# High halves one pair closer, the residual add split by banks, and loads that wait for an older store

## The chip, the cores and the metric

The kernel runs on one core of a Trainium2 chip. The metric is the device time of one execution in microseconds; the median of several runs is compared. TensorE does the matmuls and writes to PSUM (eight banks of 512 float32 columns on 128 partitions), VectorE and ScalarE work element by element, GpSimd (POOL) too but without PSUM, and SyncE (SP) issues nearly all DMAs here. Each engine runs its own queue in order; they meet only at semaphores.

## What is computed

x is 128 batches x 64 channels x 1024 times, float32. Two layers are added to it, each with a residual:

```python
# layer 0, per batch b: W and b_ chosen by session id; channels past the count masked
h = gelu(einsum('bct,bch->bht', xm, W[session_ids]) + b_)     # 64 -> 128
x = x + (einsum('bht,hs->bst', h, W2) + b2) * (t < seq_lens)  # 128 -> 64
# layer 1, per channel: causal convolution over time with a kernel K[h, 0:1024] made of 64 complex modes
K = 2 * Re(einsum('hn,hnl->hl', Ct, exp(dtA * l)))
y = irfft(rfft(x, 2048) * rfft(K, 2048))[:1024] + x * D
x = x + y * (t < length)
```

With the inputs given all seq_lens are at least 1024, so layer 0 takes the branch without a mask.

## The kernel before, in words

**Stage 1 (layer 0)** works on pairs of batches: 64 pairs, 8 to a step, 8 steps. A pair is 128 rows (2 batches x 64 channels) of 1024 times in one of NX = 8 slots of the tile xt. For pair p:

- SP loads x into the slot (load_x, L313) and copies the second batch's session weights from an SBUF table (load_w, L333). The order is written by hand in stage1_step: wait for the residual add of pair p, store the result to the scratch tensor x1_dram in two DMAs (store_x1, L318), wait until the store of the pair before has landed, load x and weights of pair p + 7 into that slot. Once a step SP loads table offsets into registers (offsets, at L325).
- x is split into two float16 parts. The high half (split_hi) is made by ScalarE (L721), and in odd pairs from step 5 (SHARE_STEP) on by VectorE (L902); it is made three pairs ahead (AHEAD + 1). The low half (split_lo, L912) is VectorE's, two pairs ahead.
- hidden (L1101, L1103) multiplies both parts by the weights: 12 matmuls, two at a time in halves of the array. ScalarE applies Gelu to both batches (L736), batch 1 first, which frees the single pair of banks that the next hidden needs.
- output (L1113) multiplies by W2 in float32 into mlp_banks, banks 6 and 7, of which there is one set. TensorE's order is hidden(p), output(p - 1), hidden(p + 1), ...
- add_mlp (L920) on VectorE adds mlp_banks, the bias and x in place over all 1024 columns, and counts x1_ready by one. output of the next pair waits for it.

Between these, GpSimd makes the tables for the convolution kernel. At step 5 TensorE multiplies the kernel's first 256 values (kernel_products, L1122), SP bounces them through DRAM (turn_kernel, L372 and L374); after step 6 they are stored in DRAM as two float16 parts (store_kernel, L381, L382), from which each channel loads a Toeplitz table (load_toeplitz, L387). The first four of these loads stand in the last step.

**Stage 2 (layer 1)** works channel by channel, 64 of them. SP loads a channel of x1_dram (128 batches x 1024), TensorE transposes it (turn, L1159), multiplies it by tables (L1184, L1189, L1207, L1216), ScalarE and VectorE split and scale, VectorE selects by length with the mask made at L1019, SP stores the output. It begins when the last pair is done: to begin sooner, channels 0 and 1 (EARLY = 2) are not loaded whole, but their rows of older pairs with load_rows (L392) and those of the last two pairs by an SBUF copy from the pair's slot (copy_rows, L396). The semaphore c_loaded[h] counts four such transfers.

The compiler does not reorder the queues; what stands in each engine's function is its order.

## Time and profile before

| | us |
|---|---|
| median of 3 runs | 624.38 (623.34 to 625.44) |
| the profiled execution | 622.38 |
| its span, first to last instruction | 620.5 |
| TensorE busy | 579.8 (93%) |
| VectorE busy | 436.9 (70%) |
| ScalarE busy | 402.6 (65%) |
| GpSimd busy | 443.9 (72%) |
| stage 1, to the end of the last residual add | 256.6 |
| first transpose of stage 2 | 264.5 |

The profile is of one execution, and its times count from the span's start. A row of a timeline gives start, duration, engine, line of the kernel, operation, output <- inputs, shape and, in brackets, how long the engine had been idle and who released it. The chain of waits is followed back from the last instruction. A busy share is an average over both stages, which have different limits.

### The profile page before, as it was taken

Reading aid. Unit: us, or ns where it says so; the run is one execution under the profiler, and the core shown is the slowest. Engines: PE = TensorE matmul, PEld = TensorE weight load, DVE = VectorE, ACT = ScalarE, POOL = GpSimd, SP = SyncE. Lnnn points to the kernel's source line nnn. Section 1 sums busy time; section 2 is a strip of 40 time slices with the busy share of each in tenths; the row PEclk is TensorE's granted clock in tenths of the full one; section 3 lists DMA queues with packets and bytes.
Section 4 is the critical chain, followed back from the end, with each engine's and each line's share of the span. In section 5 each row is a group of like instructions: output and inputs, shape, how many; then the busy total and the mean of one; then the engine's idle time right before and its main releaser. Section 6 shows DMA issues by size and latency. Waiting matters only on the chain.

```text
span 620.5 us, 17218 instructions
## 1 busy us (share of the span) xinstructions
PE 579.8 (93%) x5744; PEld 411.1 (66%) x5745; DVE 436.9 (70%) x745; ACT 402.6 (65%) x703; POOL 443.9 (72%) x550
## 2 busy tenths in 40 slices
PE   6987999999898988389999999999999999999996
PEld 4222333332432322189999999999999999999995
DVE  5575778877687877347777777777777777777774
ACT  4898999898676777145555566655555665555553
POOL 3828999999989000228888888888888888888880
PEclk9998999999999999879999999999999999999999
DMA  6796989998979997765787788887777887777743
GB/s 183 230 303 202 310 286 318 286 320 286 295 202 309 295 312 204 240 239 176 212 222 214 216 226 227 221 219 208 219 207 223 223 224 224 212 212 214 217 127 137
DMA packets 63387, 145.83 MB, mean 235 GB/s; under 512 B 9323, under 2 KB 30582, under 8 KB 63350
## 3 DMA queue, kind: packets, MB, share of 16 engines
q1 hardware_dynamic: 62806, 145.10, 78.2%
q8 instruction: 20, 0.33, 0.2%
q10 hardware_dynamic: 544, 0.27, 0.2%
q14 instruction: 17, 0.14, 0.1%
HBM read 75.93 MB, written 67.27 MB: 231 GB/s over the span
## 4 chain that ended last, share of the span: by engine, by line
PE 65%; DMA 17%; SPq 10%; issue 3%; DVE 2%; ACT 2%; ACTq 0%; DVEq 0%
PE psum L1207 20%; DMA x_scratch<-xt 12%; PE psum L1184 11%; PE psum L1216 10%; PE psum L1159 9%; PE psum L1113 5%; PE psum L1189 3%; SPq L318 3%; PE psum L1101 3%; SPq L333 3%; PE psum L1166 2%; DMA xt<-in_x_dram 2%; SPq L313 2%; DVE xt L920 1%; SPq L325 1%
## 5 line engine op out<-in xcount | busy, mean ns | idle before, releaser
L1207 PE MATMUL psum<-toep,xs 128*128 128x256 f16 (+1 forms) x1536 | 158.8, 246 | 0.0
L736 ACT ACTIVATE hid<-psum,bias_all 128x1024 f32<-128x1024 f32 x128 | 135.5, 1109 | 30.0 <-PE psum L1103 29.9
L788 ACT ACTIVATE state<-psum 128x128 f16<-128x128 f32 x192 | 53.3, 278 | 144.3 <-PE psum L1184 128.7
L1207 PEld LDWEIGHTS psum<-toep,xs 128*128 128x128 f16 x1536 | 131.9, 98 | 10.5
L1113 PE MATMUL psum<-hid,w_sb 128*64 128x512 f32 x512 | 125.3, 607 | 8.6 <-DVE xt L920 4.3
L920 DVE SCALAR_TENSOR_TENSOR xt<-psum,b_col,xt 128x1024 f32<-128x1024 f32 x64 | 82.1, 1283 | 64.1 <-PE psum L1113 64.0
L959 DVE SCALAR_TENSOR_TENSOR xs<-psum,xs 128x512 f16<-128x512 f32 x128 | 88.5, 691 | 53.7 <-ACT xs L777 53.7
L486 POOL TENSOR_TENSOR gen<-far_u,near_c 128x512 f32 (+2 forms) x66 | 69.2, 1048 | 61.7 <-issue 56.8
L1101 PE MATMUL psum<-xs,w_tab 64*128 64x512 f16 x384 | 97.0, 387 | 12.6 <-ACT hid L736 12.3
L1184 PE MATMUL psum<-xs,in_tab 128*128 128x128 f16 x1152 | 96.3, 220 | 1.0 <-DVE xs L959 0.7
L1103 PE MATMUL psum<-xs,w_second 64*128 64x512 f16 x384 | 97.0, 388 | 0.0
L990 DVE COPY_PREDICATED xt<-iota_t,psum 128x512 f32<-128x512 int32 x128 | 94.4, 739 | 1.5 <-ACT psum L794 1.5
L1101 PEld LDWEIGHTS psum<-xs,w_tab 64*128 x384 | 31.8, 95 | 95.6 <-issue 67.3
L980 DVE SCALAR_TENSOR_TENSOR state<-psum,state 128x128 f16<-128x128 f32 x192 | 54.7, 285 | 53.0 <-ACT state L788 52.9
L912 DVE SCALAR_TENSOR_TENSOR xs<-xt,channel_scale,xs 128x1024 f16<-128x1024 f32 x64 | 91.4, 1428 | 0.3 <-issue 0.3
L487 POOL TENSOR_TENSOR gen<-gen,gen_t 128x512 f32<-128x512 f32 (+1 forms) x66 | 85.0, 1289 | 5.0
L1159 PE MATMUL psum<-ident,xt 128*128 128x128 f32 x512 | 78.8, 278 | 7.5 <-DMA xt<-xt 7.5
L1113 PEld LDWEIGHTS psum<-hid,w_sb 128*64 128x64 f32 x512 | 36.2, 138 | 73.1 <-issue 69.7
L486 POOL TENSOR_TENSOR turn_tab<-turn_hl,ident 128x256 f16<-128x256 f16 x64 | 39.3, 614 | 59.9 <-PE psum L1216 59.9
L777 ACT ACTIVATE xs<-psum 128x512 f16<-128x512 f32 x128 | 75.6, 590 | 9.8 <-PE psum L1159 9.8
L1184 PEld LDWEIGHTS psum<-xs,in_tab 128*128 128x128 f16 x1152 | 75.5, 98 | 3.0 <-issue 1.6
L794 ACT ACTIVATE psum<-psum 128x512 f32<-128x512 f32 x128 | 75.7, 592 | 1.7 <-PE psum L1216 1.7
(155 smaller groups left out, 767.1 us busy)
## 6 DMA issues: line engine op xcount, KB each, us to landing
xt<-in_x_dram SPq DMA_DIRECT2D x64, 512.0 KB, 5.2
x_scratch<-xt SPq DMA_DIRECT2D x128, 256.0 KB, 4.0
out_dram<-xt SPq DMA_DIRECT2D x64, 512.0 KB, 3.0
xt<-x_scratch SPq DMA_DIRECT2D x62, 512.0 KB, 5.3
toep<-k_halves SPq DMA_DIRECT2D x64, 128.0 KB, 6.0
w_second<-w_tab SPq DMA_DIRECT2D x64, 32.0 KB, 4.8
xt<-x_scratch SPq DMA_DIRECT2D x2, 448.0 KB
ws_raw<-in_L_cond_W_sess_dram ACTq DMA_DIRECT2D x1, 256.0 KB, 4.0
```

What stands on the lines that cost most here:

```text
L486: mul = lambda o, a, b: nc.gpsimd.tensor_tensor(o, a, b, ALU.mult)
L736: nc.scalar.activation(hid[:, s % 2, j, :], flat(hid_banks(s, j)), ACT.Gelu, bias=bias_all[:, bass.ds(2 * p + j, 1)], scale=UNSCALE).then_ ...
L912: V.scalar_tensor_tensor(out=xs[:, s % NS, 1, :], in0=xt[:, s, :], scalar=channel_scale[:, bass.ds(p, 1)], in1=xs[:, s % NS, 0, :], op0=AL ...
L920: V.scalar_tensor_tensor(out=xt[:, s, :], in0=flat(mlp_banks), scalar=b2_col[:, 0:1], in1=xt[:, s, :], op0=ALU.add, op1=ALU.add).then_inc( ...
L959: V.scalar_tensor_tensor(out=u_lo[:, s % 2, blocks, :].rearrange("p k b -> p (k b)"), in0=turn_bank(q), scalar=SCALE, in1=u_hi[:, s % 2, b ...
L990: V.copy_predicated(xt[:, s % NX, cols], mask[:, cols].bitcast(I32), backwards).then_inc(out_ready, 1)
L1101: M(hid_banks(s, 0)[:, bank, :], w_flat[:, bass.ds(at[s] + weight * HID, HID)], xs[0:H, s % NS, half, cols], start=n == 0, stop=n == 2)
L1103: ins = M(hid_banks(s, 1)[:, bank, :], w_second[H:P, s, weight, :], xs[H:P, s % NS, half, cols], start=n == 0, stop=n == 2)
L1113: ins = M(mlp_banks[j * H:(j + 1) * H, bank, :], w2_sb[:], hid[:, s % 2, j, bank * HALF:(bank + 1) * HALF], start=True, stop=True)
L1159: ins = nc.tensor.transpose(turn_bank(q)[:, b * P:(b + 1) * P], xt[:, s, k * P:(k + 1) * P], ident[:])
L1184: ins = M(state_bank(c), in_tab[:, s % 2, table, b, :], u_halves[half][:, s % 2, PER * c + b, :], start=b == 0 and n == 0, stop=c == 0 and ...
L1207: M(y[:, 0:CHUNK - b * P], u_halves[u][:, s % 2, PER * c + b, :], toep[:, s % NT, half, b * P:CHUNK], start=c % 2 == 0 and b == 0 and n == ...
```

## The change

- parts_of(h): channels 0 and 1 are put together of six transfers, channel 2 of two, the others of one.
- split_hi is made two pairs ahead on both engines; VectorE makes high before low.
- add_mlp without mask makes two adds, one for each bank of mlp_banks, each waiting for its own count of o_ready; o_ready and x1_ready count two a pair. output waits for the earlier add bank by bank.
- SP loads pair p + 6 after the store of pair p - 2 has landed.
- store_kernel stands at s = 2 of step 6 and the first four load_toeplitz at s = 4 to 7 of that step, behind the wait for the stored kernel; before, they were behind step 6 and in the last step.
- In the last step the rows of the last four pairs of channels 0 and 1 are copied (pairs 60 and 61 at s = 5, 62 and 63 each before its own store), the rows before them are loaded at s = 6. Channel 2's first rows are loaded at s = 7, its last 16 after all stores.
- VectorE makes the length mask behind the first splits of stage 2 in place of ahead of them.

```diff
--- before.py
+++ after.py
@@ -289,6 +289,10 @@
         CSTEPS = H // NX
         EARLY = 2
 
+        def parts_of(h):
+
+            return 6 if h < EARLY else 2 if h == EARLY else 1
+
         def by_dve(i, s):
 
             return (not isinstance(i, int) or i >= SHARE_STEP) and s % 2 == 1
@@ -335,36 +339,45 @@
 
             def stage1_step(i, first, last, midway=None):
                 if not first:
-                    at = offsets(i * NX + NX - 1, 1 if last else NX)
+                    at = offsets(i * NX + NX - 2, 2 if last else NX)
                 else:
-                    at = offsets(NX, NX - 1)
-                    at = (0, *at)
+                    at = offsets(NX, NX - 2)
+                    at = (0, 0, *at)
                 for s in range(NX):
                     if midway and s == 2:
                         midway()
                     p = i * NX + s
-                    sp.wait_ge(x1_ready, p + 1)
-                    if last and s == NX - 1:
+                    sp.wait_ge(x1_ready, 2 * p + 2)
+                    if last and s >= NX - 2:
                         for h in range(EARLY):
-                            copy_rows(h, PAIRS - 1, s)
+                            copy_rows(h, p, s)
                     store_x1(p, s)
-                    if not (last and s > 0):
-                        nxt = (s + NX - 1) % NX
-                        if not (first and s == 0):
-                            sp.wait_ge(x1_stored[nxt], 32 * (i + (1 if s > 0 else 0)))
-                            load_x(p + NX - 1, nxt)
-                            load_w(nxt, at[s])
-                    if last and 0 < s <= NT:
-                        load_toeplitz(s - 1, s - 1)
+                    if not (last and s >= 2) and not (first and s < 2):
+                        nxt = (s + NX - 2) % NX
+                        sp.wait_ge(x1_stored[nxt], 32 * (i + (1 if s >= 2 else 0)))
+                        load_x(p + NX - 2, nxt)
+                        load_w(nxt, at[s])
                     if last and 3 <= s < 3 + EARLY:
                         sp.wait_ge(x1_stored[s - 3], 32 * STEPS)
                         load_rows(s - 3, 0, 2 * (PAIRS - NX))
+                    if last and s == NX - 3:
+                        for n in (NX - 4, NX - 3):
+                            for h in range(EARLY):
+                                copy_rows(h, i * NX + n, n)
                     if last and s == NX - 2:
-                        for n in range(EARLY, s):
+                        for n in range(EARLY, NX - 4):
                             sp.wait_ge(x1_stored[n], 32 * STEPS)
                         for h in range(EARLY):
-                            load_rows(h, 2 * (PAIRS - NX), 2 * (PAIRS - 2))
-                            copy_rows(h, PAIRS - 2, s)
+                            load_rows(h, 2 * (PAIRS - NX), 2 * (PAIRS - 4))
+                    if last and s == NX - 1:
+                        load_rows(EARLY, 0, 2 * (PAIRS - NX))
+                    if not last and not first and isinstance(i, int) and i == SPLIT_STEP:
+                        if s == 2:
+                            store_kernel()
+                        if s >= NX - NT:
+                            if s == NX - NT:
+                                sp.wait_ge(s_kstored, 64)
+                            load_toeplitz(s + NT - NX, s + NT - NX)
 
             def turn_kernel():
 
@@ -421,10 +434,8 @@
             stage1_step(K_STEP, False, False, midway=turn_kernel)
             for i in range(K_STEP + 1, SPLIT_STEP + 1):
                 stage1_step(i, False, False)
-            store_kernel()
             for i in range(SPLIT_STEP + 1, STEPS - 1):
                 stage1_step(i, False, False)
-            sp.wait_ge(s_kstored, 64)
             stage1_step(STEPS - 1, False, True)
 
 
@@ -448,10 +459,11 @@
 
             for s in range(NX):
                 sp.wait_ge(x1_stored[s], 32 * STEPS)
-            for s in range(EARLY, NX):
-                if s == NX - 2:
+            load_rows(EARLY, 2 * (PAIRS - NX), 2 * PAIRS)
+            for s in range(EARLY + 1, NX):
+                if s == NX - 4:
                     for h in range(EARLY):
-                        sp.wait_ge(c_loaded[h], 64)
+                        sp.wait_ge(c_loaded[h], 16 * parts_of(h))
                 load_channel(s, s)
             stage2_step(0, True, False)
             with sp.Fori(1, CSTEPS - 1) as i:
@@ -730,7 +742,7 @@
                     p = i * NX + s
                     act.wait_ge(h_ready, p + 1)
                     if not (first and s < 2):
-                        act.wait_ge(o_ready, p - 1)
+                        act.wait_ge(o_ready, 2 * p - 2)
                     for j in (1, 0):
                         act.sem_inc(act_passed, 1)
                         nc.scalar.activation(hid[:, s % 2, j, :], flat(hid_banks(s, j)), ACT.Gelu,
@@ -738,7 +750,7 @@
                                              scale=UNSCALE).then_inc(gelu_done, 1)
                         if with_kernel and s == 0 and j == 1:
                             evacuate_kernel()
-                    over, slot = divmod(s + AHEAD + 1, NX)
+                    over, slot = divmod(s + AHEAD, NX)
                     if not (last and over) and not by_dve(i + over, slot):
                         split_hi(i + over, slot, first and not over)
 
@@ -748,7 +760,7 @@
             act.wait_ge(s_wraw, 16)
             nc.scalar.activation(w_tab[:, :, 0, :], ws_raw[:], ACT.Copy, scale=SCALE).then_inc(s_whi, 1)
             act.wait_ge(s_scale, 1)
-            for s in range(AHEAD + 1):
+            for s in range(AHEAD):
                 split_hi(0, s, True)
             act.wait_ge(s_bias, 1)
             step(0, True, False)
@@ -915,29 +927,31 @@
 
             def add_mlp(i, s, masked):
                 p = i * NX + s
-                dve.wait_ge(o_ready, p + 1)
                 if not masked:
-                    V.scalar_tensor_tensor(out=xt[:, s, :], in0=flat(mlp_banks), scalar=b2_col[:, 0:1],
-                                           in1=xt[:, s, :], op0=ALU.add, op1=ALU.add).then_inc(x1_ready, 1)
+                    for half in range(2):
+                        cols = slice(half * HALF, (half + 1) * HALF)
+                        dve.wait_ge(o_ready, 2 * p + half + 1)
+                        V.scalar_tensor_tensor(out=xt[:, s, cols], in0=mlp_banks[:, half, :], scalar=b2_col[:, 0:1],
+                                               in1=xt[:, s, cols], op0=ALU.add, op1=ALU.add).then_inc(x1_ready, 1)
                     return
+                dve.wait_ge(o_ready, 2 * p + 2)
                 if not (isinstance(p, int) and p == 0):
-                    dve.wait_ge(x1_ready, p)
+                    dve.wait_ge(x1_ready, 2 * p)
                 dve.sem_inc(dve_passed, 1)
                 V.tensor_scalar(tmp[:], flat(mlp_banks), b2_col[:, 0:1], None, ALU.add).then_inc(tmp_done, 1)
                 dve.wait_ge(tmp_done, 2 * p + 1)
                 V.scalar_tensor_tensor(out=tmp[:], in0=iota_t[:], scalar=seq_pair[:, bass.ds(p, 1)],
                                        in1=tmp[:], op0=ALU.is_lt, op1=ALU.mult).then_inc(tmp_done, 1)
                 dve.wait_ge(tmp_done, 2 * p + 2)
-                V.tensor_tensor(xt[:, s, :], xt[:, s, :], tmp[:], ALU.add).then_inc(x1_ready, 1)
+                V.tensor_tensor(xt[:, s, :], xt[:, s, :], tmp[:], ALU.add).then_inc(x1_ready, 2)
 
             def step(i, last, masked):
                 for s in range(NX):
                     over, slot = divmod(s + AHEAD, NX)
                     if not (last and over):
+                        if by_dve(i + over, slot):
+                            split_hi(i + over, slot)
                         split_lo(i + over, slot)
-                    over, slot = divmod(s + AHEAD + 1, NX)
-                    if not (last and over) and by_dve(i + over, slot):
-                        split_hi(i + over, slot)
                     add_mlp(i, s, masked)
 
             def stage1(masked):
@@ -1015,13 +1029,13 @@
 
                 dve.wait_ge(s_lens, 16)
                 link(V.tensor_copy(len_f[:], len_i[:]))
-                dve.wait_ge(x1_ready, PAIRS)
-                V.tensor_scalar(mask, iota_t[:], len_f[:, 0:1], None, ALU.is_lt).then_inc(mask_ready, 1)
-                dve.wait_ge(mask_ready, 1)
+                dve.wait_ge(x1_ready, 2 * PAIRS)
                 split_in(0, 0)
                 split_out(0, 0)
                 split_u(0, 0, 0)
                 split_u(0, 0, 1)
+                V.tensor_scalar(mask, iota_t[:], len_f[:, 0:1], None, ALU.is_lt).then_inc(mask_ready, 1)
+                dve.wait_ge(mask_ready, 1)
                 step2(0, True, False)
                 with dve.Fori(1, CSTEPS - 1) as i:
                     step2(i, False, False)
@@ -1106,18 +1120,18 @@
 
             def output(p, s, first):
                 pe.wait_ge(gelu_done, 2 * p + 2)
-                if not first:
-                    pe.wait_ge(x1_ready, p)
                 for bank in range(2):
+                    if not first:
+                        pe.wait_ge(x1_ready, 2 * p - 1 + bank)
                     for j in range(2):
                         ins = M(mlp_banks[j * H:(j + 1) * H, bank, :], w2_sb[:],
                                 hid[:, s % 2, j, bank * HALF:(bank + 1) * HALF], start=True, stop=True)
-                ins.then_inc(o_ready, 1)
+                    ins.then_inc(o_ready, 1)
 
             def kernel_products():
 
                 pe.wait_ge(s_gmat, 1)
-                pe.wait_ge(x1_ready, K_STEP * NX - 1)
+                pe.wait_ge(x1_ready, 2 * (K_STEP * NX - 1))
                 for h in range(H):
                     ins = M(kpsum[:, h, :], far_u[:, h, 0, :], emat[:, h, :], start=True, stop=True)
                 ins.then_inc(s_kmm, 1)
@@ -1151,7 +1165,7 @@
             def turn(i, s, q, first):
                 h = i * NX + s
                 if q == 0:
-                    pe.wait_ge(c_loaded[s], 16 * (i + (4 if s < EARLY else 1)))
+                    pe.wait_ge(c_loaded[s], 16 * (i + parts_of(s)))
                 if not (first and s == 0):
                     pe.wait_ge(u_split, 2 * h - 1 + q)
                 for b in range(NB // 2):
@@ -1237,7 +1251,7 @@
                     for c in range(1, CHUNKS):
                         carried(i, s, c)
 
-            pe.wait_ge(x1_ready, PAIRS)
+            pe.wait_ge(x1_ready, 2 * PAIRS)
             turn_gen(0, 0)
             turn(0, 0, 0, True)
             turn(0, 0, 1, True)
```

## Rows read from the trace of the kernel before

**Rows 1.** Chain that ended last: start us, us, what it was.
```profile
253.89 6.71 DMA x_scratch<-xt
...
262.75 1.75 DMA xt<-xt
...
264.54 1.13 PE psum L1159 x4
...
597.72 0.99 PE psum L1207 x12
...
603.13 0.99 PE psum L1207 x12
```

**Rows 2.** Timeline of VectorE: start, duration, line, [idle before <- releaser].
```profile
54.92 1.28 DVE L920 SCALAR_TENSOR_TENSOR xt<-psum,b_col,xt 128x1024 f32<-128x1024 f32 x1 [6.12 <-PE psum L1113]
...
159.08 1.28 DVE L920 SCALAR_TENSOR_TENSOR xt<-psum,b_col,xt 128x1024 f32<-128x1024 f32 x1 [0.43 <-PE psum L1113]
...
166.95 1.28 DVE L920 SCALAR_TENSOR_TENSOR xt<-psum,b_col,xt 128x1024 f32<-128x1024 f32 x1 [5.25 <-PE psum L1113]
...
188.91 2.30 DVE L912 SCALAR_TENSOR_TENSOR xs<-xt,channel_scale,xs 128x1024 f16<-128x1024 f32 x1
...
197.66 1.27 DVE L912 SCALAR_TENSOR_TENSOR xs<-xt,channel_scale,xs 128x1024 f16<-128x1024 f32 x1
...
255.30 1.28 DVE L920 SCALAR_TENSOR_TENSOR xt<-psum,b_col,xt 128x1024 f32<-128x1024 f32 x1 [2.12 <-PE psum L1113]
```

**Rows 3.** Timeline of an undisturbed pair, residual add and next output matmuls.
```profile
88.98 1.28 DVE L920 SCALAR_TENSOR_TENSOR xt<-psum,b_col,xt 128x1024 f32<-128x1024 f32 x1 [0.63 <-PE psum L1113]
...
90.41 1.94 PE L1113 MATMUL psum<-hid,w_sb 128*64 128x512 f32 x8
```

**Rows 4.** Timeline of TensorE, output matmuls of the last pair.
```profile
253.32 1.94 PE L1113 MATMUL psum<-hid,w_sb 128*64 128x512 f32 x8 [1.47 <-DVE xt L920]
```

**Rows 5.** Timeline of TensorE and ScalarE behind a late load.
```profile
195.14 1.15 ACT L721 ACTIVATE xs<-xt,channel_scale 128x1024 f16<-128x1024 f32 x1 [3.78 <-DMA xt<-in_x_dram]
...
197.42 0.38 PE L1101 MATMUL psum<-xs,w_tab 64*128 64x512 f16 x1 [1.80 <-ACT hid L736]
...
198.82 1.94 PE L1113 MATMUL psum<-hid,w_sb 128*64 128x512 f32 x8
...
199.05 2.12 ACT L736 ACTIVATE hid<-psum,bias_all 128x1024 f32<-128x1024 f32 x2 [0.76 <-PE psum L1103]
...
200.69 0.39 PE L1101 MATMUL psum<-xs,w_tab 64*128 64x512 f16 x1
```

**Rows 6.** Waits of SP's queue, 0 to 265 us: us in total, times, longest.
```profile
SPq L313 <- DMA x_scratch<-xt: 21.9, 35, 1.4
...
SPq L325 <- DMA k_halves<-zeros: 2.1, 1, 2.1
```

**Rows 7.** Timeline of SP, DMA issues: start, duration.
```profile
114.47 1.15 SPq L318 DMA_DIRECT2D x_scratch<-xt  x2
...
120.69 1.14 SPq L318 DMA_DIRECT2D x_scratch<-xt  x2
...
139.58 0.91 SPq L333 DMA_DIRECT2D w_second<-w_tab  x1
...
143.08 1.16 SPq L318 DMA_DIRECT2D x_scratch<-xt  x2
...
185.12 1.25 SPq L318 DMA_DIRECT2D x_scratch<-xt  x2
...
239.35 0.59 SPq L313 DMA_DIRECT2D xt<-in_x_dram  x1
```

**Rows 8.** The page, DMA issues: count, KB, median us to landing.
```profile
xt<-in_x_dram SPq DMA_DIRECT2D x64, 512.0 KB, 5.2
```

**Rows 9.** Two stretches: busy us of each engine, granted clock, DMA share, GB/s.
```profile
55.00:160.00 105.00, 101.28 (x610) 33.34 (x608) 83.87 (x62) 93.36 (x89) 102.36 (x124) 1.00 0.91 294
256.50:264.50 8.00, 0.44 (x2) 0.20 (x2) 1.65 (x5) 0.38 (x1) 3.36 (x3) 0.64 0.51 197
```


## The prediction

> **What bounds the kernel now.** I read the page's time slices first, then the chain of waits, then the timelines of the engines it names. The chain falls into two stages. From 264.5 us on it is TensorE alone, one channel every 5.41 us [rows 1]; nothing in the change touches that loop, so stage 2 is worth only what its start is worth. Stage 1 ends with the 64th residual add at 255.30 and its 1.28 us [rows 2], and the first transpose of stage 2 starts at 264.54 [rows 1], so 8.0 us lie between the two.
>
> Inside stage 1 the slices of the page show TensorE nearly always busy, but it is not its work that sets the pace. A residual add starts at 88.98 and the next output matmuls at 90.41, 1.43 later [rows 3]; outputs start at 253.32 and their add at 255.30, 1.98 later [rows 2, 4]: 3.41 us in all, which is the step of the undisturbed pairs, a closed loop through the one pair of PSUM banks that both use. The proof is the last pair, which has no hidden layer in front of its outputs and still comes no sooner: TensorE idles 1.47 us for the add [rows 4]. Where a load came late instead, hidden starts at 197.42, outputs at 198.82, next hidden at 200.69 [rows 5]: 1.40 + 1.87 = 3.27 us is what TensorE alone needs. 0.14 us a pair is hidden behind the add.
>
> The second bound is SP. It waits 21.9 us in 35 places for the store of the pair before, ahead of a load [rows 6]. That makes it late, and then loads are late. From 54.92 to 159.08 are 30 intervals, 104.2 us, 1.9 more than 30 x 3.41; from 166.95 to 255.30 are 24, 88.35 us, 6.5 more [rows 2]. Other gaps of stage 1 are the trigonometric tables (ahead of 54.92) and the kernel products (159.08 to 166.95).
>
> **Residual add by banks.** Each add becomes two of half the columns. Half an add costs about 0.69 us (half of 1.28 is 0.64, the rest is a second start; bounds 0.64 and 0.75), so VectorE gets 0.1 us more in a pair in which it idles 0.63 [rows 3]. Bank 0 is added while bank 1 is computed; bank 1's half ends 0.75 us after the outputs, and the hidden matmuls of 1.40 cover it. The loop through the banks is open, the add is off the path, and TensorE is next at 3.27. The last add ends 0.6 us earlier for its halving. A second wait in the middle of the outputs has only matmuls behind it and is met by then.
>
> **High halves two ahead.** The work is the same, one pair later. New is a chain without slack from a third buffer: hidden to Gelu 1.63 (197.42 to 199.05 [rows 5]), the two Gelus 2.0 to the next instruction, high half 1.15 [rows 5], low half 1.27 [rows 2], 0.2 of hand-overs: 6.3 us for two pairs, 3.13 a pair, below 3.27. I cost it at nothing while the low half stays under 1.55 us; with GpSimd busy it has taken up to 2.30 [rows 2], so I put 0.5 us on the middle stretch. In odd pairs of the last steps VectorE makes high and low back to back, then two half adds, about 3.3 us against 3.27; the even ones have 0.75 less. Nothing again.
>
> **Loads wait for the store two back.** All of the 21.9 us of waits go, since a store has had a further pair to land. A load now is issued six pairs ahead and is needed by the high half two pairs ahead, so its time to land is as before. SP's own work remains: two pairs in 6.22 us, 3.11 each, and 2.35 us a step for the register loads (140.49 to 143.08 less the usual 0.25) [rows 7]: 27.2 us for eight, 3.40 a pair. That is slower than TensorE's 3.27, but SP may fall behind. Counted from hidden matmul p, its add ends at 4.67 + 1.98 + 0.65 = 7.3 and the high half of p+6 is due at 4 x 3.27 + 1.63 + 2.0 = 16.7; of these 9.4 us the stores' issue takes 1.4 and the landing 5.2 [rows 8], which leaves 2.8. Over 30 pairs SP loses 3.9, of which 2.8 are swallowed: 98.1 + 1.1 + 0.5 = 99.7 us in place of 104.2, **4.5 off**. Its ends are 98.1 (6.1 off) and SP's pace for all, 102.0 (2.2 off). The first eight pairs give 7 x 0.14 = **1.0**, the two gaps 0.15 each and the first three pairs after the second 0.4, together **0.7**.
>
> **The last 24 pairs.** SP's stall for the bounced kernel stays where it is, ahead of the store of pair 42. Table loads move from the last step into the step before, behind the storing of the kernel, and so ahead of the last x loads. Follow SP from the store of pair 42 (185.12) to the load of pair 63 (239.35): 54.2 us [rows 7]. New in this stretch are one more pair (the lead is six), 3.1, and four table loads at 0.8 (estimate, from the 0.91 of a table copy [rows 7]), 3.2. Gone are about eight store waits of 0.63 (21.9 / 35), 5, and the wait of 2.1 for the stored kernel [rows 6], now two pairs later and met. That is 53.4. Pair 42's store comes 6.2 earlier (4.5 + 1.0 + 0.7), at 178.9; so the last load is issued at 232.3, lands at 237.5; high and low half 2.1 and 0.1, hidden 1.40, outputs of pair 62 and 63 with little between, 2 x 1.94 + 0.6, half an add 0.7: 246.3, in place of 256.6. TensorE's pace alone would give about 240, so this stretch is still bound by SP and its loads, and the moved table loads are the reason that it gains no more. **10.3 off** up to here, 4.1 of it in the last 24 pairs.
>
> **Between the stages.** Now SP, in the issue of pair 62, waits for the last stores (6.71 us to land), then issues six transfers, of which the copy lands 1.75 later [rows 1]. After the change only the copies of pair 63 follow the last add: rows up to pair 59 are in before, 60 to 62 are copied earlier. SP is 1.5 us late there (extra copies and row loads, 3.3 to 3.5 a pair), the issue takes 0.7, landing 1.75 at an empty queue [rows 1] to 5.2 in a full one [rows 8]; I take 3.2, nearer the first since the copy is small. 5.4 in place of 8.0, **2.6 off** (bounds 4.1 and 0.6). The Trainium skill, DMA: Bandwidth & Descriptors, Queues, rings and completion order, says that a transfer's semaphore counts only after every earlier write of the same DMA engine; the copy would then be signalled behind the store of pair 62, some 1 us later than I take; no row here shows it. The mask now stands behind the first splits instead of in the idle time: up to 0.75, I take **0.3 more**. Channel 2 comes in two loads, needed 8.7 us after the first transpose and there about then: nothing, at worst 1.5.
>
> **The sum.** 10.3 + 2.6 - 0.3 = 12.6 us off the profiled span of 620.5: 607.9, a profiled time of 609.8 (622.38 less 12.6). The median of the runs is 2.0 above the profiled one, so 611.8 us.
>
> **Rivals.** *DMA or SP keeps the pace.* From 55 to 160 the DMA engines are 0.91 busy at 294 GB/s [rows 9]; 1.08 MB a pair (512 KB in, 512 KB out, 32 KB of table) at 294/0.91 = 323 GB/s is 3.35 us. If that, or SP's 3.40, holds from the first pair, the add's halving buys nearly nothing, stalls shrink only in part, and there remain about 3.5 of stage 1 and 2.3 between the stages: 618.6. For it: both figures are above 3.27. Against: the gaps ahead of 54.92 and of 166.95 [rows 2] let both catch up, and the lead absorbs 2.8. The low half at 1.9 under GpSimd gives the same pace (3.43) in the middle stretch. The page Advanced Engine Details and Errata (Trainium skill), GPSIMD Details, says that GpSimd shares an interface with VectorE instructions of two SBUF inputs, as the low half is. The trace agrees, with 2.30 us for one beside a busy GpSimd and 1.27 for one beside an idle one [rows 2]; by that rule the middle stretch would gain 2 rather than 4.5 and the time be 614.
>
> *Table loads starve the end.* If the four transfers land slowly and hold up x loads in their queue besides SP's time, 4 x 1.2 more, and the copies wait for full queues: 12.6 - 4.8 - 2 = 5.8 off; with the first rival, nothing is left: 624.
>
> *Slower: loads and stores pile up.* The wait for the store one back also keeps only two stores in flight. Without it, three stores and the loads share the engines. From a load's issue to the store six pairs later are 11.5 us and its landing, so the pace is (11.5 + landing)/6: 2.8 at 5.2, 3.41 at 9. At 10.5 us it is 3.67, 0.26 over now, 14 us over 54 pairs, less what else is won, about 10: 628. The slowest store now took 6.71 [rows 1] and demand per pair doesn't rise, so it is unlikely.
>
> *Faster still: the clock.* TensorE's granted clock averages 0.64 between the stages [rows 9]; a shorter idle time could spare it the lower level (1.2 GHz) and with TensorE's pace held in full, 18 off: 606. *The change does not do what it says*: the loop through the banks is as I describe only if the halves really alternate; no sign against it.
>
> **How the numbers follow.** Forecast 611.8, chance 0.60, own range 608 to 616. Pace kept by DMA or SP (616 to 620) 0.18. Starved end, about no change, 0.08. Piled up, slower, 0.06. Faster still (under 608) 0.08. The range of 8 in 10 takes the forecast and most of both neighbours: 606.5 to 619.5. A measurement tells about 0.3% (1.9 us) from no change: faster 0.86, same 0.08, slower 0.06.
>
> **What would show it.** Output matmuls 3.27 apart in the first pairs; no SP wait on a store in a load; adds 30 intervals apart in 98 to 102 us; a stall for x loads behind the bounced kernel and in the last ten pairs; first transpose 4 to 7 us behind the last add. I am wrong if undisturbed pairs stay at 3.41, if x loads land later than 6 us, or if the last load is issued after 236.

## The result, and the profile after

| us | before | after |
|---|---|---|
| median of 12 runs each, same chip | 623.47 (618.90 to 626.17) | 617.71 (616.18 to 619.09) |
| the profiled execution, its span | 622.38, 620.5 | 618.42, 616.5 |
| last residual add ends | 256.58 | 256.48 |
| first transpose of stage 2 | 264.54 | 260.73 |

The ratio is 0.9923, with a 95% interval of 0.9899 to 0.9947: 0.8% faster, about 5 us. The forecast had been 12.6 us off; the time lies in the range, but near the first rival's 618.6. By the profiled executions nearly all of the gain lies between the stages. The chain of waits at the end (start us, us, what; against [rows 1]):

```profile
243.90 1.16 ACT xs L733
...
247.69 0.67 DVE xs L914
...
251.02 0.47 SPq L322
...
258.69 1.99 DMA xt<-xt
260.73 1.13 PE psum L1173 x4
```

The last adds, from VectorE's timeline (start, us, operation, idle before; against [rows 2]):

```profile
254.87 1.61 DVE L934 SCALAR_TENSOR_TENSOR xt<-psum,b_col,xt 128x512 f32<-128x512 f32 x2 [0.79 <-PE psum L1127]
```

They end at 256.48, no earlier than before, although the opening of the loop worked. The output matmuls of the first pairs, from TensorE's timeline, against the 3.41 of [rows 3]:

```profile
21.50 1.94 PE L1127 MATMUL psum<-hid,w_sb 128*64 128x512 f32 x8
...
24.77 1.94 PE L1127 MATMUL psum<-hid,w_sb 128*64 128x512 f32 x8
...
31.30 1.94 PE L1127 MATMUL psum<-hid,w_sb 128*64 128x512 f32 x8
```

They are 3.27 apart, as worked out (the last row is the fourth, 9.80 behind the first). What is lost again is seen at the loads of x. ScalarE still waits for them, in three places of the last 24 pairs for 2.6 to 3.1 us each, and once more at the end (its timeline; the bracket is the wait):

```profile
188.19 1.15 ACT L733 ACTIVATE xs<-xt,channel_scale 128x1024 f16<-128x1024 f32 x1 [2.79 <-DMA xt<-in_x_dram]
...
211.20 1.15 ACT L733 ACTIVATE xs<-xt,channel_scale 128x1024 f16<-128x1024 f32 x1 [2.59 <-DMA xt<-in_x_dram]
...
235.47 1.15 ACT L733 ACTIVATE xs<-xt,channel_scale 128x1024 f16<-128x1024 f32 x1 [3.11 <-DMA xt<-in_x_dram]
...
243.90 1.15 ACT L733 ACTIVATE xs<-xt,channel_scale 128x1024 f16<-128x1024 f32 x1 [1.06 <-PE psum L1117]
```

The last is the high half of pair 62. The count of TensorE's that it needs (hidden of pair 59) had long been met, so the profile names the wrong one: x of pair 62, issued at 236.57, landed 7.2 us later, at 243.8.

SP's waits for a store ahead of a load, 21.9 us in [rows 6], have no row any more. SP's waits over the run, the two largest of stage 1 (us in total, times, longest):

```profile
SPq L322 <- DVE xt L934: 20.9, 18, 5.6
SPq L387 <- DMA k_bounce<-k_raw: 4.1, 1, 4.1
```

But SP's issues have grown. From 20 to 245 us, 56 loads of x took 0.70 us each in place of 0.48, and 56 table copies 0.85 in place of 0.77: (0.22 + 0.08) x 56 = 17 us of the 21.9 came back as issue time. The other 5 are seen as longer waits for the adds (20.9 in place of 15.7). SP's timeline, two pairs without a wait and the first store one step later (against [rows 7]; the wider gap ahead of the last row is the register loads of a step):

```profile
84.35 1.16 SPq L322 DMA_DIRECT2D x_scratch<-xt  x2
85.79 0.35 SPq L317 DMA_DIRECT2D xt<-in_x_dram  x1
86.28 0.86 SPq L337 DMA_DIRECT2D w_second<-w_tab  x1
87.43 1.16 SPq L322 DMA_DIRECT2D x_scratch<-xt  x2
88.80 0.66 SPq L317 DMA_DIRECT2D xt<-in_x_dram  x1
89.59 0.96 SPq L337 DMA_DIRECT2D w_second<-w_tab  x1
90.83 1.15 SPq L322 DMA_DIRECT2D x_scratch<-xt  x2
...
112.52 1.15 SPq L322 DMA_DIRECT2D x_scratch<-xt  x2
```

Eight pairs took 28.17 us, 3.52 each, where the prediction had 3.40; before it was 28.8 with the waits. The last x load shows the same:

```profile
181.66 1.24 SPq L322 DMA_DIRECT2D x_scratch<-xt  x2
...
240.07 0.75 SPq L317 DMA_DIRECT2D xt<-in_x_dram  x1
```

From pair 42's store to the load of pair 63 are 58.4 us; the prediction had 53.4, and the load at 232.3. Then it lands late as well. The page has the loads landing 5.4 us after issue, against 5.2 in [rows 8]. The moved table loads are issued at 222.60, 226.19, 230.21 and 233.90; the x load just ahead of the first (at 220.71), and the five of 222 to 245 us, by their own lines (before, from 218 to 245 us, with the tables behind them: 4.8, 5.3, 5.5):

```profile
xt<-in_x_dram SPq DMA_DIRECT2D x64, 512.0 KB, 5.4
...
DMA to landing us min/median/max: 5.0/5.0/5.0
...
DMA to landing us min/median/max: 6.3/7.2/7.5
```

The stretch of [rows 9] is hardly changed (first row; then that with the stalls, and that between the stages; the three columns on the right are clock, DMA share and GB/s):

```profile
55.00:155.00 100.00, 96.46 (x586) 30.41 (x584) 80.89 (x87) 91.83 (x87) 97.60 (x118) 1.00 0.93 300
166.00:250.00 84.00, 74.47 (x432) 22.19 (x432) 66.85 (x77) 56.99 (x54) 30.82 (x42) 0.96 0.87 276
256.50:260.70 4.20, 0.44 (x2) 0.20 (x2) 0.80 (x3) 0.38 (x1) 2.18 (x3) 0.69 0.54 144
```

So the suspect is SP, or the DMA engines behind it. The experiments take the change apart and then separate these two. The kernel before ran beside each group on its chip: 621.37 us (the four single parts, and the tables), 622.24 (no copies, half the store, the tail, loads back), 620.95 (copies on ScalarE), 623.38 (late copies on ScalarE).

### The profile page after: what moved, and what is told of

Same layout as the page of the kernel before. It is cut to its first block, busy times and chain, and to the rows that moved or that the text cites. A ratio compares the mean times of both kernels' runs of the same rounds, so it can differ in the third digit from the quotient of the medians.

```text
span 616.5 us, 17300 instructions
## 1 busy us (share of the span) xinstructions
PE 579.6 (94%) x5744; PEld 407.4 (66%) x5745; DVE 444.5 (72%) x809; ACT 402.6 (65%) x703; POOL 444.5 (72%) x550
## 4 chain that ended last, share of the span: by engine, by line
PE 63%; SPq 16%; DMA 6%; ACT 6%; issue 5%; DVE 4%; ACTq 0%; DVEq 0%
PE psum L1221 21%; PE psum L1198 11%; PE psum L1230 10%; PE psum L1173 9%; SPq L322 6%; DMA xt<-in_x_dram 4%; SPq L337 4%; PE psum L1203 4%; PE psum L1115 3%; SPq L317 3%; PE psum L1180 2%; PE psum L1127 2%; ACT hid L748 2%; ACT xs L733 2%; DVE xs L924 2%
## 5 line engine op out<-in xcount | busy, mean ns | idle before, releaser
L924 DVE SCALAR_TENSOR_TENSOR xs<-xt,channel_scale,xs 128x1024 f16<-128x1024 f32 x64 | 89.8, 1403 | 44.8 <-ACT xs L733 44.4
L1115 PE MATMUL psum<-xs,w_tab 64*128 64x512 f16 x384 | 98.8, 393 | 19.9 <-DVE xs L924 12.1
L934 DVE SCALAR_TENSOR_TENSOR xt<-psum,b_col,xt 128x512 f32<-128x512 f32 x128 | 91.1, 742 | 11.0 <-PE psum L1127 9.7
L1117 PE MATMUL psum<-xs,w_second 64*128 64x512 f16 x384 | 98.8, 393 | 0.0
L499 POOL TENSOR_TENSOR gen<-gen,gen_t 128x512 f32<-128x512 f32 (+1 forms) x66 | 82.0, 1244 | 5.0
L1127 PEld LDWEIGHTS psum<-hid,w_sb 128*64 128x64 f32 x512 | 31.5, 138 | 67.8 <-issue 63.6
```

The costliest lines, as they stand in the source:

```text
L924: V.scalar_tensor_tensor(out=xs[:, s % NS, 1, :], in0=xt[:, s, :], scalar=channel_scale[:, bass.ds(p, 1)], in1=xs[:, s % NS, 0, :], op0=AL ...
L934: V.scalar_tensor_tensor(out=xt[:, s, cols], in0=mlp_banks[:, half, :], scalar=b2_col[:, 0:1], in1=xt[:, s, cols], op0=ALU.add, op1=ALU.ad ...
L1115: M(hid_banks(s, 0)[:, bank, :], w_flat[:, bass.ds(at[s] + weight * HID, HID)], xs[0:H, s % NS, half, cols], start=n == 0, stop=n == 2)
L1117: ins = M(hid_banks(s, 1)[:, bank, :], w_second[H:P, s, weight, :], xs[H:P, s % NS, half, cols], start=n == 0, stop=n == 2)
L1127: ins = M(mlp_banks[j * H:(j + 1) * H, bank, :], w2_sb[:], hid[:, s % 2, j, bank * HALF:(bank + 1) * HALF], start=True, stop=True)
```

## The experiments

**The adds alone** (before, with only this):

```diff
-                dve.wait_ge(o_ready, p + 1)
-                    V.scalar_tensor_tensor(out=xt[:, s, :], in0=flat(mlp_banks), ...
+                    for half in range(2):
+                        cols = slice(half * HALF, (half + 1) * HALF)
+                        dve.wait_ge(o_ready, 2 * p + half + 1)
+                        V.scalar_tensor_tensor(out=xt[:, s, cols], in0=mlp_banks[:, half, :], ...
```

> The kernel before with only the residual add split by banks. Theory A (loads set the pace: SP and the DMA engines need about 3.4 us a pair, however TensorE is paced): the first eight pairs run 3.27 us apart, then loads come late sooner, and of the 0.14 us a pair only 1 to 3 us stay in all: 620 to 622. Theory B (TensorE's own 3.27 us a pair holds once the add is off its path, as I predicted): 61 x 0.14 = 8 us less, 615.

620.89 us, ratio 0.9975 (0.9946 to 1.0005), as theory A had it. From add 0 to add 7 it took 22.88 us in place of 23.85. Pair 38's add ends at 159.86 in place of 160.36, the last at 254.3 in place of 256.58; the first transpose comes at 264.9, 10.6 later, since the store that SP waits for ahead of the last rows is issued no sooner (254.04, before 253.89) and takes 6.9 us to land. The waits for x grew to 20.7 us in 19 places. TensorE got faster in the first pairs, and was made to wait for x behind them.

**The loads alone** (before, with the high halves still three ahead):

```diff
-                        nxt = (s + NX - 1) % NX
-                            sp.wait_ge(x1_stored[nxt], 32 * (i + (1 if s > 0 else 0)))
-                            load_x(p + NX - 1, nxt)
+                        nxt = (s + NX - 2) % NX
+                        sp.wait_ge(x1_stored[nxt], 32 * (i + (1 if s >= 2 else 0)))
+                        load_x(p + NX - 2, nxt)
```

> The kernel before with only the order of the loads changed: six pairs ahead, behind the store two back. The high halves stay three pairs ahead, so that a load has one pair less of time (3.4 us) than in either kernel. Theory A (time to land is what is scarce; the waits on stores cost nothing net, since SP's issues take longer without them): more and longer waits for x, 3 to 10 us slower than before, 627 to 633, and SP's issues of x loads take 0.7 us in place of 0.48. Theory B (the store waits are the cost): the 8 us of stalls by late loads go, 615 to 618.

634.64 us, ratio 1.0212 (1.0168 to 1.0255): 13 us slower, the direction of theory A, but more than its 3 to 10. ScalarE waits for x twice as long as before:

```profile
ACT xs L720 <- DMA xt<-in_x_dram: 30.7, 26, 5.2
```

SP waits for no store any more, but its x loads take 0.70 us each, as in the kernel after. The removed waits are not time won for SP, and a load has one pair less of time; how the 13 us divide between the two is not shown.

**The high halves alone** (before, with the loads seven ahead):

```diff
-                    over, slot = divmod(s + AHEAD + 1, NX)
+                    over, slot = divmod(s + AHEAD, NX)
```

> The kernel before with only the high halves two pairs ahead; loads stay seven ahead, so each has one pair more to land. Theory A: the waits of ScalarE for x (15.1 us before) nearly vanish, and 5 to 8 us come off, 616 to 619. Theory C (the chain hidden, Gelu, high half, low half, hidden is what binds beside GpSimd): nothing comes off, 622 to 626, and the pairs beside the busy GpSimd run at 3.4 or more with TensorE waiting for low halves.

621.57 us, ratio 0.9995 (0.9968 to 1.0022). ScalarE's waits for x fell to 5.3 us in 5 places, as expected, and pair 60's add ended at 242.5 in place of 246.4. The expected gain (616 to 619) did not come all the same: the last add ended at 256.5. SP's timeline, where the last x load stands:

```profile
233.60 0.53 SPq L381 DMA_DIRECT2D k_halves<-k_hi  x1
...
235.46 0.60 SPq L382 DMA_DIRECT2D k_halves<-zeros  x1
238.29 1.11 SPq L318 DMA_DIRECT2D x_scratch<-xt  x2
239.44 0.59 SPq L313 DMA_DIRECT2D xt<-in_x_dram  x1
```

It is issued at 239.44, against 239.35 in [rows 7], behind the kernel's store and the wait for it. A later need of x doesn't bring an earlier load: stage 1 ends by SP's last loads.

**The kernel's store and the tables back** (after, with `store_kernel()` behind step 6, its wait ahead of the last step, and the four table loads in the last step):

```diff
-                    if not last and not first and isinstance(i, int) and i == SPLIT_STEP:
-                        if s == 2:
-                            store_kernel()
-                        ...
+                    if last and 0 < s <= NT:
+                        load_toeplitz(s - 1, s - 1)
```

> The changed kernel with the storing of the kernel and the first four table loads back where they were (behind step 6, in the last step). Theory A: the last x loads are issued about 3.5 us sooner and share the DMA engines with no table loads: 3 to 6 us less than the changed kernel, 612 to 615. Theory B (the tables cost nothing there, the stalls of the last 24 pairs come from the bounced kernel alone): as the changed kernel, 617 to 618.

618.48 us, ratio 0.9949 (0.9925 to 0.9973), against 0.9923 of the kernel after. The last add ends at 256.8, as in after; the first transpose comes 6.4 us behind it, with the tables moved 4.25. So by the traces the move pays between the stages and nothing ahead of them (the two ratios' intervals overlap). The time is that of theory B. But B's reason, that the tables cost nothing there, is not what the traces show: two effects cancel. With the tables back, the loads of x from 218 to 245 us land in

```profile
DMA to landing us min/median/max: 5.1/5.5/6.2
```

and not in 7.2: the table loads do slow the x loads beside them. In exchange the kernel's store, 2.5 us of issue, and the wait of 2.0 us for it stand directly ahead of the load of pair 62, and ScalarE waits for that. SP's timeline, then ScalarE's:

```profile
231.41 0.57 SPq L389 DMA_DIRECT2D k_halves<-k_hi  x1
...
233.32 0.60 SPq L390 DMA_DIRECT2D k_halves<-zeros  x1
236.47 1.11 SPq L322 DMA_DIRECT2D x_scratch<-xt  x2
237.62 0.59 SPq L317 DMA_DIRECT2D xt<-in_x_dram  x1
```

```profile
242.83 1.15 ACT L730 ACTIVATE xs<-xt,channel_scale 128x1024 f16<-128x1024 f32 x1 [4.07 <-DMA xt<-in_x_dram]
```

**The last rows alone** (before, with the copies, row loads and mask of the kernel after):

```diff
-                    if last and s == NX - 1:
+                    if last and s >= NX - 2:
                         for h in range(EARLY):
-                            copy_rows(h, PAIRS - 1, s)
+                            copy_rows(h, p, s)
```

> The kernel before with only the last rows changed (the last four pairs of channels 0 and 1 copied, channel 2 in two loads, the mask behind the first splits); table loads stay in the last step. Theory E (this part alone is the change's gain): the first transpose 4.5 to 6 us behind the last add in place of 8.0, ratio to before 0.993 to 0.997. Rival (the change's gain between the stages comes from the tables, which leave the last step's queues empty): 7 us or more behind the last add, ratio 0.998 to 1.001.

621.60 us, ratio 0.9994 (0.9965 to 1.0023). The last add ends at 256.55, the transpose starts at 264.95, 8.4 later: nothing gained, as the rival had it. The last step's queue still holds the table loads, and SP comes late to the copies. The chain of waits, end:

```profile
256.71 0.62 SPq L405
...
262.95 1.96 DMA xt<-xt
...
264.95 1.13 PE psum L1169 x4
```

Six copies are issued behind the last add (256.55), and those of pair 63 land at 264.9. In the kernel after, the same six copies are issued from 252.17 on. Moving the rows alone leaves SP late.

**No table copies** (after, without the 56 copies of the second weight table and their register loads):

```diff
-                        load_w(nxt, at[s])
...
-                pe.wait_ge(w_loaded[s], 16 * (i + 1))
+                if first:
+                    pe.wait_ge(w_loaded[s], 16)
```

> The changed kernel, with the weight tables copied for the first eight pairs only and no table offsets loaded into SP's registers behind them: 56 issues of 0.85 us and some 2 us a step less on SP, 3% fewer bytes. The second batch of every later pair uses the weights of a pair of the first step, so this part of the computation is left out. Theory S (SP's issue time is what paces the loads): stalls for x go, adds run 3.27 us apart nearly throughout, the last add ends near 240 and 12 to 16 us come off the changed kernel, about 603. Theory D (the DMA engines pace them, with 1.05 MB a pair): SP's x issues get longer still or loads land later, and 3 to 5 us come off, about 613.

607.93 us, ratio 0.9779 (0.9722 to 0.9836). The middle stretch takes 99.5 us, the last add ends at 247.43 and the transpose starts at 251.57; the waits for x fall to 4.4 us. That is between the two theories: the stalls for x nearly went, as S said, but from 607.93 to S's 603 some 5 us are missing. SP now has time: it waits 77.1 us for adds (20.9 in after), and its x loads take 0.69 us to issue all the same. The stretch 55 to 155 us in the two columns on the right, DMA share and GB/s:

```profile
55.00:155.00 100.00, 99.26 (x637) 30.65 (x634) 84.69 (x92) 94.11 (x90) 97.67 (x117) 1.00 0.94 312
```

The DMA engines moved 312 GB/s where they moved 300 in the kernel after: they had not been at their limit. The copies are 3% of the bytes (32 KB of 1056), but 0.85 us and a share of the register loads of SP's 3.52.

What is left of the middle stretch above 30 x 3.27 = 98.1 can be read here too. From 55 to 155 us, 19 of 30 steps from one hidden to the next took 3.27 us; the other 11 took 3.31 to 3.59, 1.4 us more in all, and they are those whose low half took 1.53 us or longer and ended 0.22 to 0.23 ahead of the hidden matmuls. One of them, from VectorE's and TensorE's timelines:

```profile
67.77 1.74 DVE L918 SCALAR_TENSOR_TENSOR xs<-xt,channel_scale,xs 128x1024 f16<-128x1024 f32 x1 [0.38 <-ACT xs L727]
...
69.73 0.38 PE L1110 MATMUL psum<-xs,w_tab 64*128 64x512 f16 x1
```

**Half the columns stored** (after, with x1 stored and read back by halves; all instructions remain):

```diff
-                sp.dma_start(x1_dram[:, bass.ds(2 * p + j, 1), :].rearrange("c b t -> (c b) t"),
-                             xt[j * H:(j + 1) * H, slot, :]).then_inc(x1_stored[slot], 16)
+                sp.dma_start(x1_dram[:, bass.ds(2 * p + j, 1), 0:HALF].rearrange("c b t -> (c b) t"),
+                             xt[j * H:(j + 1) * H, slot, 0:HALF]).then_inc(x1_stored[slot], 16)
```

> The changed kernel, storing only the first half of the columns of each pair (as many DMAs, half their bytes; stage 2 reads this half twice, so the second half of the times is left out). SP's instructions are the same, a pair moves 0.82 MB in place of 1.08. Theory D (the DMA engines pace stage 1): SP's issues shrink to 0.5 us and loads land in under 5 us, stalls for x go, 10 to 16 us off the changed kernel, about 604. Theory S (SP's own issue time): issues stay at 0.7 and 0.85, 0 to 4 us off.

604.22 us, ratio 0.9723 (0.9667 to 0.9779), as theory D had it. Middle stretch 99.7 us, last add at 243.36, transpose at 246.37.

```profile
55.00:155.00 100.00, 99.13 (x637) 30.58 (x634) 85.08 (x92) 93.91 (x90) 97.68 (x117) 1.00 0.84 246
```

The number of SP's instructions is that of the kernel after, yet an x load takes 0.48 us to issue (0.70) and a table copy 0.55 (0.85). With fewer bytes in flight SP's own time shrinks by 0.5 us a pair. (It is the bytes and not the number of packets: from 60 to 150 us the engines moved 10388 packets here and 9707 in the kernel after.) So "SP or the DMA engines" is not a clean choice: what is in flight stretches SP's issues.

**Loads seven ahead again** (after, behind the store one back):

```diff
-                        nxt = (s + NX - 2) % NX
-                            load_x(p + NX - 2, nxt)
+                        nxt = (s + NX - 1) % NX
+                            load_x(p + NX - 1, nxt)
```

> The changed kernel with loads seven pairs ahead behind the store of the pair before again; everything else as changed. Theory D or S (the waits are replaced by longer issues, the lead is what counts): high halves two ahead with loads seven ahead leave 3.4 us more to land, fewer waits for x, but the last x load is issued no sooner: within 2 us of the changed kernel. Theory B (store waits cost): 5 to 8 us slower than the changed kernel.

618.12 us, ratio 0.9931 (0.9902 to 0.9961), as expected: not to be told from the kernel after. SP waits for stores again, and its x loads take 0.49 us in place of 0.70:

```profile
SPq L317 <- DMA x_scratch<-xt: 21.0, 31, 1.7
```

The profiled execution (span 613.7) was faster than most of its runs, so that its middle stretch of 100.1 us and its last add at 252.72 are not set against the others' here. The third part of the change, the loads' order, is worth nothing beside the others that this comparison can tell (its interval is 2 us to either side). That undoes the step of the prediction that had counted most on it.

**All copies issued by ScalarE** (after, with the copies and their register loads in ScalarE's program; the second kernel also has the loads seven ahead):

```diff
-                sp.dma_start(w_second[H:P, slot, :, :]...
+                act.dma_start(w_second[H:P, slot, :, :]...
```

> The changed kernel with the 56 table copies and their register loads moved from SP's queue to ScalarE's (behind the high half of each pair, for the pair seven ahead); the same bytes, the same computation. If SP's own time is what paces the loads (3.5 us a pair, of which 0.85 for the copy and 0.3 for the register loads go), the last add ends 6 to 9 us sooner and the time is 608 to 612. If the bytes pace them, issues of x grow by what the copies leave and the time is 616 to 618. If ScalarE's issue of a copy (0.7 us) holds up its Gelus (2.1 + 1.15 of 3.27 us), stage 1 runs at 3.8 a pair and the time is above 630.

> As the one before, with loads seven ahead behind the store of the pair before. SP now has 1.15 us less to do a pair, and the wait for the store one back (4.5 us behind its issue, every pair 3.27) fits: within 1.5 us of the one before, and 1 to 2 us sooner if the lead of a pair still counts, 607 to 611.

618.41 us, ratio 0.9941 (0.9909 to 0.9973), for the first; 614.35 us, 0.9886 (0.9863 to 0.9910), for the second. Both forecasts (608 to 612, 607 to 611) were missed, the first by so much that the time alone looks like that of the rival, bytes. ScalarE's issue of a copy takes 0.49 us where SP's takes 0.85. The last 25 pairs (add 38 to add 63) took 91.5 and 91.4 us, against 98.5 in the kernel after, and the waits for x fell to 4.7 and 0.8 us. But in the early pairs ScalarE makes every high half and has little to spare: from add 7 to add 8 it took 13.9 and 13.6 us in place of 10.8, and the last adds ended at 254.15 and 251.79. What is gained late is partly paid early. (In the first, the middle stretch took 103.4 us as well, in the second 102.5.) Here the loads' order does show: 4 us between the two on one chip, their intervals just touching. Waits for x of 4.7 and 0.8 us account for part of it at most; the rest is not explained.

**Late copies on ScalarE** (up to pair 46 by SP, from pair 47 by ScalarE, which there makes every second high half only; first with the loads seven ahead, then with those of the kernel after):

```diff
+                by_act = not isinstance(i, int) or i >= K_STEP
+                    if by_act and not (last and s > 0):
+                        load_w((s + NX - 1) % NX, at[s])
```

> The kernel after with loads seven ahead behind the store one back, and the 56 table copies with their register loads issued by SP up to pair 46 and by ScalarE from pair 47 on (there ScalarE makes only every second high half). Theory A: SP's issue time holds the last x load, and ScalarE's issues cost time only where ScalarE has none to spare (with all copies on ScalarE the stretch from pair 7 to 8 grew from 10.2 to 13.6 us and pairs 8 to 38 took 102.5 us in place of 100.1). Then pairs 8 to 38 take 100 us and end at about 155.2, the last 25 pairs 91.5 as with all copies on ScalarE (97.5 with all on SP), the last add ends at 247, the first transpose starts at 252, and the time is 609 to 612 us. Rival B: the last x load is held by the DMA engines' rate, and what the earlier pairs gain is given back; the last add ends at 251 to 252 as before and the time is 614 to 616.

> The kernel after, unchanged in its loads (six ahead, store two back), with the table copies and their register loads issued by SP up to pair 46 and by ScalarE from pair 47 on. Theory A: pairs 8 to 38 as in the kernel after (103.3 us, end at 158.0), the last 25 pairs 91.5 in place of 98.5, last add at 249.5 to 250, first transpose at 254, time 611 to 613 us. Rival B: the last x load is held by the DMA engines' rate; last add at 254 to 256 and 616 to 618 us.

614.35 us, ratio 0.9852 (0.9815 to 0.9889), and 613.33 us, 0.9835 (0.9801 to 0.9869). Theory A holds for the second: 103.6 us in the middle, 91.9 for the last 25 pairs, last add at 250.96, transpose at 255.25, each within 1.5 us of what was written, the time 0.3 above its 611 to 613. The loads of x land no sooner than in the kernel after (7.4 us, median of the four from 222 to 245 us): it is the earlier issue alone that pays. SP's timeline of it, from pair 42's store to the last x load:

```profile
181.26 1.24 SPq L322 DMA_DIRECT2D x_scratch<-xt  x2
...
234.10 0.33 SPq L317 DMA_DIRECT2D xt<-in_x_dram  x1
```

52.8 us in place of 58.4, for 17 copies fewer in SP's program, 15 of them between these two marks, and with every byte still moved: the engines move 302 GB/s from 200 to 250 us (after: 286). The rival, that the DMA engines' rate holds the last load, falls for this stretch. The 15 copies had been 13.7 us of issue, and only 5.6 came back: SP now waits 8.2 us for adds between the marks, 1.8 in after, so that its issues are no longer all that holds it. The kernel with the loads seven ahead missed its forecast (609 to 612): its middle stretch took 102.7 us, not the 100 read from the profile above, and its last 25 pairs 93.3, not 91.5. Its last add at 251.19 and its time are where its rival B had put them, so that run alone would not decide; the second does. Between the two loads' orders there is no difference here. Both beat the kernel after, whose ratio is 0.9923.

## Why the prediction was wrong in size

**Held.** The loop through the banks: 3.27 a pair, and from add 0 to add 7 22.63 us in place of 23.85, 1.2 off for a forecast of 1.0. The half adds took 0.742 us each (128 of them, 91.1 us in all, as two in a row overlap), at the upper end of the bounds, and stayed off the path. Between the stages: 4.25 us in place of the forecast 5.4, inside its bounds, but by two errors that partly cancel. SP reaches the copies of pair 63 2.2 us behind the last add, not 1.5: the chain runs through its issues without a wait from the store of pair 61 (251.02) on, so that SP's list sets the start of stage 2 and not the last add. Issue and landing together then took 1.99, not 0.7 + 3.2. That the copy would be signalled behind pair 62's store, the rule named from the Trainium skill, DMA: Bandwidth & Descriptors, Queues, rings and completion order, can't be told from this: that store was issued by 257.0, and its two parts took 3.0 and 3.3 us to land, by 259.7, 1 us ahead of the copy. The mask cost nothing to be seen: behind the first transpose there are 355.8 us, before 356.0.

**Failed: "All of the 21.9 us of waits go", and 3.11 us a pair for SP.** The waits went, and 17 of the 21.9 us came back in the issues. The 3.11 had been read from pairs whose x load stood behind a wait (0.34 us); without the wait it takes 0.70 on average and up to 1.33. SP needs 3.52 a pair, register loads included. Put into the prediction's own sum: 30 x (3.52 - 3.27) = 7.5 of lag, less 2.8 of slack, is 4.7; 98.1 + 4.7 + 0.5 = 103.3 us for the middle stretch. It took 103.3 (54.70 to 158.01), where the forecast was 99.7 and before 104.16.

The exact match is partly luck: with the tables back, where this stretch has the same program, it took 104.4. And it hides a second error. With SP relieved, the middle stretch took 99.5 (no copies) and 99.7 (half the store), not 98.1: the low halves beside a busy GpSimd cost about 1.5, where I had put 0.5. The prediction's own condition (nothing while the low half stays under 1.55 us) is what the 11 slow steps above show; its size was wrong. In the kernel after TensorE waits 3.2 us for low halves in 55 to 160. So the shares are about 1.5 for the low halves and 3.7 for SP, in place of 0.5 and 1.1. (One row was misread there: the low half of 1.27 us at 197.66 in [rows 2] is not beside an idle GpSimd, which works on until 201.9. The rule holds all the same: in before, the 12 low halves from 203 to 250 us, with GpSimd idle, took 1.27 to 1.28, the 30 from 55 to 160 us, with it busy, 1.53 on average.)

**Failed: "Gone are about eight store waits of 0.63, 5" in the last 24 pairs.** The same step again: 58.4 us in place of 53.4 between the two marks of SP. The waits went, but 16 x loads took 0.80 us each in place of 0.59 and 15 copies 0.91 in place of 0.83, 4.4 us of the 5.0. With a start 2.8 late (181.66, forecast 178.9), x of pair 63 was issued at 240.07, not 232.3: 7.8 late.

**Failed: "the last load ... lands at 237.5", 5.2 us after its issue.** The moved table loads were costed as SP's time alone; they also slowed the x loads behind them, from 5.0 us just ahead of the first to 7.1 to 7.5 for the next four. And the last load is not the one that holds the end. It landed 6.3 us behind its issue, at 246.4, but VectorE made its high half only at 247.61: the chain goes through x of pair 62 (landed at 243.8), its high and low half and the add of pair 60. So the high half of pair 63 came 7.5 behind the issue of its load: 2.3 more, of which 1.1 is landing and 1.2 the queue behind pair 62. From there to the end of the last add it took 8.9 us (forecast 8.8 from the landing). 7.8 + 2.3 + 0.1 are the 10.2 between 246.3 and 256.48.

Behind the second and third stall (TensorE idle for 2.71 and 2.24 us) the granted clock stood at the lower level for one group of hidden matmuls, which came 0.42 apart where undisturbed ones are 0.21 apart; behind the first, of 2.69 us, it did not fall. TensorE's timeline behind the third stall:

```profile
235.01 0.63 PE L1115 MATMUL psum<-xs,w_tab 64*128 64x512 f16 x1
...
235.44 0.63 PE L1115 MATMUL psum<-xs,w_tab 64*128 64x512 f16 x1
...
239.53 0.38 PE L1115 MATMUL psum<-xs,w_tab 64*128 64x512 f16 x1
...
239.75 0.38 PE L1115 MATMUL psum<-xs,w_tab 64*128 64x512 f16 x1
```

These are 1.2 and 2.4 GHz; such a stall costs about 1.3 us more by it (six steps of 0.42 in place of 0.21). Both lie ahead of the 8.9 us above.

**The sum again.** Forecast 10.3 + 2.6 - 0.3; measured, in the profiled executions, 0.1 + 3.7 + 0.2 = 4.0. Stage 1's gain went to the one assumption on SP, but for 2.3 us that went to the landing and the queue behind it and 1 to the low halves. The 0.1 also holds two parts for which there was no term: the first add ended 1.5 us earlier than before (21.23), and the gap ahead of pair 8 took 1.2 more (10.84 in place of 9.66). Why is not shown; the tables-back kernel, with the same program up to there, had its first add at 22.35, so that about 1 us in such ends of single traces is chance. From first to last add stage 1 took 235.25 us, before 233.89, and its last 25 pairs 98.5, before 96.2. Two of the three signs of being wrong came: x loads landing later than 6 us, and a last load behind 236. The first rival, that SP keeps the pace and "stalls shrink only in part", had the mechanism and by chance the time; it had 3.5 left of stage 1, where 0.1 was. "Table loads starve the end" is half right: they slow the x loads by 2 us, but their copies behind the last add did not wait for full queues (landing 1.99). "Loads and stores pile up" fell as told (landing 4.0 and 5.4, not 9), but in the kernel with the loads alone a form of it is seen: 13 us slower, with loads one pair closer to their need.

**What the parts are worth.** Adds alone -0.5 us, high halves alone +0.2, last rows alone -0.6 (none of the three clear of nothing), loads alone +13.3; all, with the tables moved, -5.8. The tables were not moved alone. So the parts are worth something only jointly. That the high halves one pair later pay back what the adds' speed and the later loads take from the lead, and that rows and tables free SP's queue at the end only together, fits the traces; no run has just these pairs.

**Open.** How much of an issue's length is SP's own work and how much is waiting for room behind it. Half the bytes shorten it, and so does a wait ahead of it; copies from ScalarE's queue took 0.49 at the same load of the engines. Without the copies SP idled 77.1 us and a load's issue stayed at 0.69. That speaks for what is in flight in SP's own queue rather than for the engines' total, but no run changes the one without the other. Nor is it shown why the step from add 7 to add 8 grows by 3 us when ScalarE issues copies there.

## What to carry to other kernels

A wait that stands ahead of a DMA issue on a busy queue is partly an issue time in disguise: before counting it as a gain, look what the same issue takes where no wait stood ahead of it, and take the sum of wait and issue. Where the last loads of a stage set its end, count every instruction of the issuing engine up to them; what helps is to take instructions out of that program (here 17 small copies, 5.6 us), more than to reorder its waits. And measure the parts of a joint change singly: here the four that were measured alone gave nothing or a loss.

## What the hardware showed beyond that

- A load of 512 KB took SP 0.34 us to issue behind a wait, 0.70 on average without one, and up to 1.33; a copy of 32 KB took 0.55 with half of the stored bytes, 0.85 with all, and 0.49 from ScalarE's queue. The row with the longest:

```profile
195.31 1.33 SPq L317 DMA_DIRECT2D xt<-in_x_dram  x1
```

and a copy from ScalarE's queue, in the kernel with the late copies there:

```profile
202.40 0.49 ACTq L780 DMA_DIRECT2D w_second<-w_tab  x1
```

The Trainium skill, DMA: Bandwidth & Descriptors, Issuing engines are not separate DMA queues, says that issuing from several engines saves only the sequencer's time, "which is usually small relative to the DMA itself". The first half agrees: with 17 copies on ScalarE the loads land as late after their issue as before, and only the issue is earlier. The second does not fit here: the last load was issued 5.6 us earlier for 17 copies of 32 KB.

- Splitting VectorE's add of 1024 columns from PSUM in two costs 2 x 0.742 in place of 1.28 us, of which VectorE's busy time shows 0.14 a pair (91.1 us in place of 82.1 over 64 pairs), and lets the first half start a bank earlier.
- Table loads of 128 KB beside loads of 512 KB take these from a median of 5.5 to 7.2 us to landing, though the engines move no more (289 GB/s from 222 to 234 us; with the tables back, 313). In that stretch 1052 of 1797 packets are under 2 KB, with the tables back 469 of 1356; that the smaller pieces are the reason is likely, not shown.
- Of three stalls of TensorE in the last 24 pairs (2.69, 2.71 and 2.24 us) the granted clock fell to the lower level behind the second and third, for one group of hidden matmuls each, and not behind the first, which was as long.
